# Adaptive-norm block with a selective scan and a top-2 expert layer: issue order of weights and sorted tokens, and two transposes one step later

**Profile.** One profiled execution on the slowest core, in us unless ns is written; L12 is line 12 of the kernel. 1 busy time (PEld: TensorE's weight loads), 2 busy tenths in 40 slices (PEclk: granted clock), 3 DMA queues, 4 the chain that ended last, 5 costly groups with the idle time before them and its releaser, 6 DMA issues.

```text
span 1463.9 us, 36709 instructions
## 1 busy us (share of the span) xinstructions
PE 1169.7 (80%) x13860; PEld 943.1 (64%) x13860; DVE 982.8 (67%) x2503; ACT 831.7 (57%) x1661; POOL 818.8 (56%) x749
## 2 busy tenths in 40 slices
PE   2499897979797979989797979799897979793542
PEld 0267666767585858677685858586776768582442
DVE  3287886858686877868586868778695857672210
ACT  1674574746575666757465756667574757341321
POOL 2543554565757574756656575747666563426332
PEclk7599998989898999989898989999898989896866
DMA  4000004233333333242333333332414233333343
GB/s 108 15 4 7 17 19 138 61 105 110 116 103 116 102 116 103 66 132 62 106 109 116 103 116 102 114 106 64 146 52 125 82 114 98 116 107 115 104 136 84
DMA packets 148128, 136.08 MB, mean 93 GB/s; under 512 B 15088, under 2 KB 110832, under 8 KB 147952
## 3 DMA queue, kind: packets, MB, share of 16 engines
q1 hardware_dynamic: 138464, 116.27, 26.7%
q0 software_dynamic: 8192, 16.79, 3.8%
q10 hardware_dynamic: 1296, 0.68, 0.2%
HBM read 102.23 MB, written 31.46 MB: 91 GB/s over the span
## 4 chain that ended last, share of the span: by engine, by line
PE 55%; SPq 12%; DVE 11%; DMA 9%; issue 8%; ACT 4%; POOL 1%; DVEq 0%; POOLq 0%; ACTq 0%
PE scan_ps L1175 12%; PE work L1282 11%; PE scan_ps L1195 9%; PE up_ps L1325 8%; SPq L418 8%; DMA xg<-slots_in 7%; PE y_ps L1214 5%; PE work L1221 5%; SPq L388 4%; DVE scan_ps L887 3%; DVE state L896 2%; ACT decay L659 2%; PE work L1243 1%; PE work L1272 1%; DMA w_batch<-in_w_ffn 1%
## 5 line engine op out<-in xcount | busy, mean ns | idle before, releaser
L887 DVE TENSOR_TENSOR scan_ps<-scan_ps,state 128x512 f32<-128x512 f32 x512 | 333.6, 693 | 208.2 <-PE scan_ps L1175 205.8
L659 ACT ACTIVATE decay<-dt,neg_a 128x256 f32<-128x256 f32 x1024 | 425.6, 499 | 1.1 <-DVE dt L926 0.5
L896 DVE TENSOR_SCALAR state<-scan_ps 128x512 f32<-128x512 f32 x512 | 329.2, 684 | 81.8 <-PE scan_ps L1195 80.2
L1175 PE MATMUL scan_ps<-ident,decay 128*128 128x128 f32 x2048 | 309.8, 291 | 19.8 <-DVE state L896 14.6
L1175 PEld LDWEIGHTS scan_ps<-ident,decay 128*128 128x128 f32 x2048 | 239.4, 148 | 71.8 <-DVE state L896 56.1
L678 ACT ACTIVATE xg_t<-work 128x512 f32<-128x512 f32 x64 | 38.4, 599 | 333.9 <-PE work L1221 215.0
L1195 PE MATMUL scan_ps<-dtx_tok,b_rows 32*128 32x128 f32 x4096 | 220.3, 297 | 7.8 <-DVE scan_ps L887 7.7
L1195 PEld LDWEIGHTS scan_ps<-dtx_tok,b_rows 32*128 32x128 f32 x4096 | 168.6, 186 | 81.4 <-DVE scan_ps L887 59.0
L1221 PE MATMUL work<-ident,xg 128*128 128x128 f32 x256 | 49.3, 324 | 176.6 <-DMA xg<-slots_in 172.0
L533 POOL DMA_INDIRECT slots_in<-h,place x128 | 127.0, 992 | 100.5 <-DVE place L1115 51.9
L1214 PE MATMUL y_ps<-state,c_diag 128*32 128x128 f32 x4096 | 165.8, 280 | 0.0
(11 more groups left out here) (147 smaller groups left out, 1472.9 us busy)
## 6 DMA issues: line engine op xcount, KB each, us to landing
w_batch<-in_w_ffn SPq DMA_DIRECT2D x256, 256.0 KB, 3.8
xg<-slots_in SPq DMA_DIRECT2D x64, 256.0 KB, 4.4
slots_out<-yo SPq DMA_DIRECT2D x64, 256.0 KB, 3.1
x_in<-in_x SPq DMA_DIRECT2D x64, 64.0 KB, 2.3
x_res<-in_x SPq DMA_DIRECT2D x64, 64.0 KB, 3.5
out_y<-base SPq DMA_DIRECT2D x64, 64.0 KB, 1.8
slots_in<-xg SPq DMA_DIRECT2D x4, 512.0 KB, 5.6
slots_in<-h,place POOLq DMA_INDIRECT x128, 2.2
```

The costliest lines, as they stand in the source:

```text
L659: nc.scalar.activation(decay[:, groups, n, :], dt[:, q % 2, tokens].rearrange("p (g b) -> p g b", b=BQ), ACT.Exp, scale=neg_a[:, n:n + 1]) ...
L887: nc.vector.tensor_tensor(half_of(i), half_of(i), rows_of_state(k + 1, i), ALU.mult).then_inc(decayed, 1)
L896: nc.vector.tensor_scalar(rows_of_state(k, i), half_of(i), -CLIP, CLIP, ALU.max, ALU.min).then_inc(state_done, 1)
L1175: last = nc.tensor.matmul(scan_ps[:, g // 2, g % 2 * D:(g % 2 + 1) * D], decay[:, at // BQ, :, :].rearrange("p n b -> p (n b)"), ident[:, ...
```

**Timings so far.**

| what | value |
|---|---|
| time, median of 3 | 1462.16 us (1458.35 to 1463.18) |
| the profiled execution: its own time, its span | 1466.17 us, 1463.9 us |
| granted TensorE clock, mean | 0.892 of full speed |
| TensorE matmuls busy | 1169.7 us, 80% |
| VectorE, ScalarE, GpSimd busy | 982.8, 831.7, 818.8 us |
| chain that ended last | TensorE 55%, sync queue 12%, VectorE 11%, DMA 9% |
| of that chain: register loads L418, loads of xg, weight issues L388 | 8%, 7%, 4% |
| ScalarE table load (L645), mean | 1283 ns |
| loads of w_batch and xg: issue to landing, median | 3.8 us, 4.4 us |
| indirect scatter (L533): issue to landing, median | 2.2 us |

**Task.**

```python
h = layernorm(x) * (1 + ca) + sa
x = x + ga * attn(h)        # selective scan over 256 tokens, 32 states per feature, clipped at +-10
h = layernorm(x) * (1 + cb) + sb
x = x + gb * ffn(h)

# attn, each token: in_proj, depthwise conv of 4 taps, silu, then
state = clip(state * exp(dt * A) + dt * B * x, -10, 10)
y = sum_n C[n] * state[:, n]            # then * silu(z), out_proj, residual, layernorm

# ffn: 8 experts of 128 -> 256 -> 128, the two best of each token, and one shared
probs = softmax(x @ Wg); topv, topi = top_k(probs, 2)
moe = sum of cw[t, e] * (gelu(x @ Wu[e]) @ Wd[e])
out = gelu(x @ W1) @ W2 + moe
```

**Modification.** The transposes of sorted batches 0 and 1 move from steps 7 and 8 to steps 8 and 9, on TensorE by the table and on ScalarE by the copies that follow them. On the sync engine the register loads are made four at a time instead of 16 together, and the order of issues becomes weights 0, tokens 0 and 1, weights 1, tokens 2 and 3, weights 2 and 3; before it was weights 0 and 1, tokens 0 to 3, weights 2 and 3.

```diff
@@ WORK
-    (7, "a", "ffn", "turnx0"), (7, "b", "ffn", "down4"),
-    (8, "a", "ffn", "turnx1"),
+    (7, "b", "ffn", "down4"),
+    (8, "a", "ffn", "turnx0"),
+    (9, "a", "ffn", "turnx1"),
@@ sync engine
+            def find_experts(q, m):
+
+                return [sp.value_load(expert[0:1, q % 2, s:s + 1], min_val=0, max_val=E - 1)
+                        for s in range(m * PER, (m + 1) * PER)]
+
@@ sync engine, body
                     sp.wait_ge(expert_done, q + 1)
-                    experts = [sp.value_load(expert[0:1, q % 2, s:s + 1], min_val=0, max_val=E - 1)
-                               for s in range(BATCHES * PER)]
+                    experts = find_experts(q, 0)
                     load_weights(0, q, experts)
+                    experts += find_experts(q, 1)
+                    sp.wait_ge(scattered, GATHERS * (q + 1))
+                    load_slots(0, q)
+                    load_slots(1, q)
                     load_weights(1, q, experts)
-                    sp.wait_ge(scattered, GATHERS * (q + 1))
-                    for m in range(BATCHES):
-                        load_slots(m, q)
+                    experts += find_experts(q, 2) + find_experts(q, 3)
+                    load_slots(2, q)
+                    load_slots(3, q)
                     load_weights(2, q, experts)
                     load_weights(3, q, experts)
@@ scalar engine, body
                         nc.scalar.activation(rt[:, 1, :], rt[:, 0, :], ACT.Exp).then_inc(gap_exp, 1)
+                    if k == 8 and ffn:
                         keep_slots(0, c)
                     if k == 9 and ffn:
                         keep_slots(1, c)
```

**After the run.** The edit saved 9.4% of the run time.

| | before | after |
|---|---|---|
| time, median | 1462.43 us (4 runs) | 1324.23 us (4 runs, 1321.74 to 1327.49) |
| ratio, 95% interval | | 0.9061 [0.9034, 0.9089] |
| the profiled execution: time, span | 1466.17, 1463.9 us | 1325.64, 1323.4 us |
| granted TensorE clock, mean | 0.892 | 0.972 |
| TensorE matmuls busy, for the same 13860 matmuls | 1169.7 us | 1138.0 us |

The account below looks back on a forecast made before the run. It took a transfer, the late sorted tokens, and not an engine, as the bound at the change's place: 8.5 us saved in each of 14 rounds (119) plus 10 make 129, so 1462 - 129 = 1333 us, leaning to 1341, range 1318 to 1378.

Parts of the forecast that it names:

- The stall vanishes: TensorE before the transposes of sorted batch 0: tokens leave some 5 us earlier, land before the request, 9.5 us wait vanishes.
- the scatter: Sync queue's issue of the tokens: the scatter decides it, last issue ending at 778.4 and landing by about 780.3.
- The low clock: TensorE's work behind the vanished wait: about 1.5 us a round lost at a low clock goes too.
- 2.5 us a round taken back: VectorE's wait for GpSimd's normalisation factors, and batch 0's gelu behind copy and table load: 2.5 us for both.
- The last two rounds: Rounds with no scan to fill the wait: earlier issue and moved product save about 5 us each, 10 us.
- The lean to 1341: Whole kernel: 1341 us preferred to the sum of 1333, as scan waits may take back another half microsecond a round.

**Why the prediction was right, and in which steps it was not.**

**The main cause.** In each of the 16 rounds with an expert stage TensorE had waited for the sorted tokens, the 512-row batches that the sync engine loads for the expert layer, 172.0 us in all; after the change 23.5 us are left, in the two rounds without a scan. The tokens arrived too late for two reasons, and the change acts on both. In the round looked at, the sync engine issued them 14.3 us after VectorE had the expert numbers ready, behind 16 register loads and eight weight transfers; now it issues them at 9.1 us. And TensorE now asks one step later, at 15.6 us, where it asked at 11.2. With the new queue alone the kernel took 1342.3 us, with the later transposes alone 1422.9, with both 1324.2, against 1462: the queue is the larger part. The queue's gain needs the register loads in fours: with all 16 ahead of the first weights the changed kernel took 1342.1 us.

**The stall vanishes: right.** The prediction had the tokens issued 5 us earlier, landed ahead of the request, and 9.5 us of wait gone in each round with a scan, from the one round it read. They are issued 5.2 us earlier in that round and 4.1 on average, the wait removed was 9.3 us on average, and no wait is left in the rounds with a scan. It also said that the scatter, and not the sync engine, would then decide the issue. The queue's waits after show it: the sync engine waits for the scatter in all 16 rounds, 42.4 us in all.

**The low clock: right, somewhat small.** After the stall the granted clock had been 0.66 for 4.9 us, and the prediction gave 1.5 us a round for it:

```profile
791.66:796.56 4.90, 4.90 (x32) 4.78 (x32) 2.55 (x10) 3.77 (x10) 3.30 (x3) 0.66 0.23 69
```

In the 14 rounds with a scan the same 11928 matmuls are busy 964.9 us before and 937.1 after, 2.0 us for each round; in the stretch after the tokens the clock is now 1.00, the higher of its two levels, 2.4 GHz.

**2.5 us a round taken back: about the right size, from other shares.** It named two holders, VectorE's wait for GpSimd's factors and the gelu behind copy and table load. Both are there. But they do not add: with GpSimd's piece moved away the kernel took 1324.9 us, no less, with the gelu's wait alone removed 1310.9, with both removed 1294.8. In the changed kernel the gelu's wait makes step 9 of a round 1.8 us longer, and VectorE's wait lies in its shadow: with that wait gone the step was as long, and the next one 0.1 us shorter. In its place stands a third holder that was not foreseen: VectorE's normalisations became longer, 598 ns on average and not 349, where they now run at the same time as GpSimd's instructions, and step 11 is 1.1 us longer. When the GpSimd piece was moved, the normalisations were back at 350 ns and step 11 at its old length.

From the expert numbers of the first round to those of the first round without a scan (208.3 to 1319.6 us before, 207.3 to 1198.9 after) the 14 rounds with a scan are 119.7 us shorter together, 8.5 each. The prediction said 8.5 each, 119. That it is so exact is in part luck: the wait was 0.2 us smaller than its term, the clock's share 0.5 larger, and what was taken back 0.4 larger.

**The last two rounds: the step that failed.** The prediction gave these two rounds, which have no scan to fill the wait, about 5 us each, 10 in all, for the earlier issue and for the shared expert's product that moves ahead of the transposes. They saved 9.8 and 10.0 us, 20 in all: the expert numbers of the first of them are ready 120.7 us earlier, those of the second 130.5, and the span ends 140.5 us earlier. In the last round before (expert numbers ready at 1382.41):

```profile
1402.90 1.09 PE L1221 MATMUL work<-ident,xg 128*128 128x128 f32 x4 [21.11 <-DMA xg<-slots_in]
...
1404.67 3.78 PE L1282 MATMUL work<-w_shared,hid 128*128 128x128 f32 x16 [0.69 <-ACT xg_t L678]
```

and after (expert numbers ready at 1251.95):

```profile
1263.24 0.94 SPq L404 DMA_DIRECT2D xg<-slots_in  x2
...
1266.29 1.08 PE L1231 MATMUL work<-ident,xg 128*128 128x128 f32 x4 [12.16 <-DMA xg<-slots_in]
```

The transposes start at 14.3 us and not 20.5, 6.2 us earlier. Only 2.4 us of that come from the earlier issue (11.3 us after the expert numbers, 13.7 before); 3.7 come from the landing: the tokens are in use 3.05 us after the issue where it had been 6.75, with 1 MB of weights issued long before them and not 2 MB just before. And the shared product, 3.78 us there at the low clock, moves into the wait. So the term of 10 us was mis-sized, and measured 20. The two things it names come to 2.4 and 3.8 us a round; the faster landing has no part in it.

**The lean to 1341: wrong as well.** From the sum of 1333 us the prediction leaned to 1341, for half a microsecond a round that no row carried. The measured 1324.2 lies within its range of 1318 to 1378, below both. Without that step and with 20 us for the last two rounds the sum would have been 1323.

**What to carry to other kernels.**

Compare two moments, measured from the same event: when a transfer lands and when its reader asks. Moving the landing ahead pays until it meets the request; then there is no wait left to take away, so two remedies for one wait do not add (119 and 39 us singly, 138 together). On a queue that one engine serves in order, count the scalar register loads (0.57 us each here) and the bytes ahead of the urgent transfer, and put the rest behind it. When a wait that was removed brings nothing, compare the lengths of the steps: it may lie in the shadow of a second wait, and the moved work may cost as much at its new place. Here 13 and 0 us singly became 29 together. Rounds without the usual work need their own sum: in this kernel the last two gave 20 us of the 138.

**What the runs showed of the hardware.**

- GpSimd's elementwise work holds up small VectorE instructions on SBUF. A normalisation of a 128x128 tile takes about 0.34 us alone; in the kernel after, where it meets GpSimd's work, five of them took 3.63 us, and the mean over 80 rose from 349 to 598 ns. Of these 80, 23 took 0.7 to 1.5 us, and each of the 23 ran at the same time as a GpSimd instruction; of the other 57 only two did. Moving one GpSimd piece of 3.8 us elsewhere brought the mean back to 350, and two instructions of 0.16 us that lay beneath its new place took 1.4 and 1.6 us:

```profile
740.12 3.63 DVE L870 TENSOR_SCALAR h<-x_in,mv,rstd 128x128 f32<-128x128 f32 x5
740.54 1.27 POOL L594 TENSOR_TENSOR o<-o,gate_beta 128x512 f32<-128x512 f32 x1
741.88 1.28 POOL L601 TENSOR_TENSOR x<-o,x_res 128x512 f32<-128x512 f32 x1
...
744.41 1.25 PE L1185 MATMUL scan_ps<-ident,decay 128*128 128x128 f32 x8 [1.47 <-DVE state L906]
```

  The Trainium skill, "SBUF — State Buffer", section "SBUF: two separate sides", says that VectorE and GpSimd share a pair of ports by an exclusive lock, held for a whole instruction, while the other "fully blocks"; on VectorE's side it names instructions in a mode with two ports or with two inputs in SBUF. By that rule the trace agrees: most of the lengthened instructions take 1.0 to 1.6 us, the order of one GpSimd instruction of 1.3 to 1.9 us, and in the round shown two of the five took 1.43 us each and ended 0.1 us after a GpSimd instruction did. VectorE's instructions of the scan, which read PSUM, kept their means of 684 and 694 ns.
- How long a transfer takes to land depends on what was issued shortly before it. The same 256 KB of tokens began to be used 6.4 us after their issue directly behind 2 MB of weights (DMA share 0.95), 5.5 us directly behind 1 MB, and 3.6 us when the last of that 1 MB had been issued 4.3 us earlier; over the 14 rounds with a scan the three are 5.7 to 7.5, 4.6 to 6.7 and 2.8 to 3.6 us. In the last round of the changed kernel it was 3.05 us. The Trainium skill, "DMA: Bandwidth & Descriptors", section "Two DMAs through the same engine are not ordered", says that within one queue of one DMA engine descriptors start in order and overlap. The numbers fit that; no run here separates the order in the queue from the mere sharing of the DMA engines with other transfers.
- The granted clock stays low for a while after a long wait. When TensorE had stood idle for 9.5 us the clock was at 0.50 of full speed, and 0.66 on average in the 4.9 us of work behind it. In the kernel with the queue alone and in the one with 16 register loads together, TensorE's waits for the tokens in the rounds with a scan were shorter: the 16 of 0.6 to 1.9 us left the clock at 1.00, and of the 12 of 2.0 to 3.0 us nine were followed by a stretch at 0.50.
